# A decoder's first phase: the MLP's pre-activation products placed between a unit's transposes and outputs, its second product split around the output projection

## What was changed

In steps 1 to 3 (step 0 keeps its order):

- the first-layer product of hidden block 0 stands ahead of `transposes(0)`; that of block `u` + 1 stands between `transposes(u)` and `outputs(u)`. ACT stores block 0 between the exponentials of units 0 and 1, and block `u` + 1 at the end of its work on unit `u`;
- the first Silu stands on ACT ahead of the copy of unit 3's `probsT_a`, the second behind that copy, and the last two behind the copy of `oT`;
- the second layer's product is split: block 0 stands between `transposes(3)` and `outputs(3)`, block 1 ahead of the output projection, blocks 2 and 3 behind it. Each waits for its own Silu only. The sum goes to bank 1 in place of bank 3, and DVE reads it there.

```diff
--- before.py
+++ after.py
@@ -955,6 +955,23 @@
                             last = pe.matmul(bank[7][r, cols], vtok[0:WIN, b, c + 1, r], probsT_b[:, s, h * P:(h + 1) * P], start=False, stop=True)
                     last.then_inc(pv_a.sem, 1)
 
+                def pre_activation(k):
+                    if k > 0:
+                        pe.wait_ge(*z_copied.at(i, k))
+                    pe.matmul(bank[1][:], w1T[:, k * P:(k + 1) * P], xin[:, :, M:KW], start=True, stop=True).then_inc(zT_a.sem, 1)
+
+                def predict(k):
+                    if k == 0:
+                        pe.wait_ge(*z_copied.at(i, FC))
+                    pe.wait_ge(*hT_a.at(i, k + 1))
+                    last = pe.matmul(bank[1][:], w2T[:, k, :], hT[:, k, 0:T], start=(k == 0), stop=(k == FC - 1))
+                    if k == FC - 1:
+                        last.then_inc(pred_a.sem, 1)
+
+                def project():
+                    pe.wait_ge(*oT_copied.at(i))
+                    pe.matmul(bank[0][:], w["L0_attn_woT"][:], oT[:, 0:T], start=True, stop=True).then_inc(swa_ready.sem, 1)
+
                 scores(0)
 
                 if not is_first(i):
@@ -963,31 +980,38 @@
                 for u in range(nu):
                     if u + 2 < nu:
                         scores(u + 2)
+                    if not is_first(i) and u == 0:
+                        pre_activation(0)
                     transposes(u)
+                    if not is_first(i):
+                        if u + 1 < FC:
+                            pre_activation(u + 1)
+                        else:
+                            predict(0)
                     outputs(u)
-
-                    if u == 0:
-                        pe.wait_ge(load_w.sem, 16 * len(loads_w))
-                    elif u < FC:
-                        pe.wait_ge(*z_copied.at(i, u))
-                    if u < FC:
-                        pe.matmul(bank[1][:], w1T[:, u * P:(u + 1) * P], xin[:, :, M:KW], start=True, stop=True).then_inc(zT_a.sem, 1)
+                    if is_first(i) and u < FC:
+                        if u == 0:
+                            pe.wait_ge(load_w.sem, 16 * len(loads_w))
+                        pre_activation(u)
                 pe.wait_ge(*max_a.at(i))
 
-                pe.wait_ge(*oT_copied.at(i))
-                pe.matmul(bank[0][:], w["L0_attn_woT"][:], oT[:, 0:T], start=True, stop=True).then_inc(swa_ready.sem, 1)
+                if not is_first(i):
+                    predict(1)
+                project()
+                if not is_first(i):
+                    predict(2)
+                    predict(3)
                 if is_first(i):
                     pe.matmul(bank[2][:, 0:M], w["L0_attn_woT"][:], oT[:, T:T + M], start=True, stop=True).then_inc(swa_ready.sem, 1)
                     for k in range(FC):
                         last = pe.matmul(bank[1][:, M * (k + 1):M * (k + 2)], w1T[:, k * P:(k + 1) * P], xin[:, 0, 0:M], start=True, stop=True)
                     last.then_inc(zT_a.sem, 1)
-                pe.wait_ge(*hT_a.at(i))
-                for k in range(FC):
-                    last = pe.matmul(bank[3][:], w2T[:, k, :], hT[:, k, 0:T], start=(k == 0), stop=(k == FC - 1))
-                if is_first(i):
+                    pe.wait_ge(*hT_a.at(i))
+                    for k in range(FC):
+                        pe.matmul(bank[3][:], w2T[:, k, :], hT[:, k, 0:T], start=(k == 0), stop=(k == FC - 1))
                     for k in range(FC):
                         last = pe.matmul(bank[4][:, 0:M], w2T[:, k, :], hT[:, k, T:T + M], start=(k == 0), stop=(k == FC - 1))
-                last.then_inc(pred_a.sem, 1)
+                    last.then_inc(pred_a.sem, 1)
 
                 pe.wait_ge(*e_ready.at(i))
                 for c in range(NC):
@@ -1451,10 +1475,22 @@
                                               accum_out=stats[0:n, s, 8 + h:9 + h])
                     last.then_inc(exp_a.sem, 1)
 
+                def pre_activation(k):
+                    act.wait_ge(*zT_a.at(i, k + 1))
+                    act.activation(zs[:, k, 0:T], bank[1][:], ACT.Identity, bias=b1[:, k:k + 1]).then_inc(z_copied.sem, 1)
+
+                def silu(k):
+                    act.wait_ge(*z_copied.at(i, k + 1))
+                    act.activation(hT[:, k, 0:T], zs[:, k, 0:T], ACT.Silu).then_inc(hT_a.sem, 1)
+
                 exponentials(0)
+                if not is_first(i):
+                    pre_activation(0)
                 exponentials(1)
                 for u, (b, c) in enumerate(units[:nu]):
                     s = u % 2
+                    if not is_first(i) and u == FC - 1:
+                        silu(0)
                     act.wait_ge(*pT_a.at(i, u + 1))
                     if c is None:
                         act.copy(probsT_a[0:M, s].rearrange("p (h q) -> p h q", h=H0)[:, :, 0:M],
@@ -1463,16 +1499,18 @@
                         act.copy(probsT_a[:, s], bank[3][:]).then_inc(pTa_copied.sem, 1)
                     if u + 2 < nu:
                         exponentials(u + 2)
-                    if u < FC:
-                        act.wait_ge(*zT_a.at(i, u + 1))
-                        act.activation(zs[:, u, 0:T], bank[1][:], ACT.Identity, bias=b1[:, u:u + 1]).then_inc(z_copied.sem, 1)
+                    if is_first(i) and u < FC:
+                        pre_activation(u)
+                    elif not is_first(i) and u + 1 < FC:
+                        pre_activation(u + 1)
+                if not is_first(i):
+                    silu(1)
                 act.wait_ge(*pv_a.at(i))
                 act.copy(oT[:, 0:T], bank[7][:]).then_inc(oT_copied.sem, 1)
                 if is_first(i):
                     act.copy(oT[:, T:T + M], bank[1][:, 0:M]).then_inc(oT_copied.sem, 1)
-                act.wait_ge(*z_copied.at(i, FC))
-                for k in range(FC):
-                    act.activation(hT[:, k, 0:T], zs[:, k, 0:T], ACT.Silu).then_inc(hT_a.sem, 1)
+                for k in range(0 if is_first(i) else 2, FC):
+                    silu(k)
                 if is_first(i):
                     act.wait_ge(*zT_a.at(i))
                     for k in range(FC):
@@ -1759,7 +1797,7 @@
 
                 dve.wait_ge(*vT_copied.at(i))
                 dve.wait_ge(*pred_a.at(i))
-                last = dve.scalar_tensor_tensor(eT[:, 0:T], bank[3][:], b2[:, 0:1], vT_all[:, bass.ds(i * T, T)], ALU.add, ALU.subtract)
+                last = dve.scalar_tensor_tensor(eT[:, 0:T], bank[3 if is_first(i) else 1][:], b2[:, 0:1], vT_all[:, bass.ds(i * T, T)], ALU.add, ALU.subtract)
                 if is_first(i):
                     chain.link(dve.scalar_tensor_tensor(eT[:, T:T + M], bank[4][:, 0:M], b2[:, 0:1], vT_mem[:], ALU.add, ALU.subtract))
                     last = dve.tensor_scalar(eT[:, T:T + M], eT[:, T:T + M], float(B), None, ALU.mult)
```

## The computation

```python
B, S, D = x.shape                                   # 8, 256, 128
x_in = jnp.concatenate([pm, x], axis=1)             # 64 memory tokens in front
out_swa = _swa(x_in, wq, wk, wv, wo)                # windowed attention, 4 heads, window 64
k_flat, v_flat = x_in.reshape(-1, D), out_swa.reshape(-1, D)
def _mlp(w1, b1, w2, b2, x):
    return jax.nn.silu(x @ w1.T + b1) @ w2.T + b2
def loss_fn(params):
    return 0.5 * jnp.sum((_mlp(*params, k_flat) - v_flat) ** 2)
grads = jax.grad(loss_fn)((w1, b1, w2, b2))
upd = ...                                           # one step of descent
out_mem = _mlp(*upd, k_flat)
...                                                 # gates, cross attention, experts, second layer
```

## Where the time went without the edit

| what | value |
|---|---|
| runs (median; lowest; highest) | 993.28 us; 990.33 us; 1000.54 us |
| the profiled execution | 990.89 us, span 989.2 us |
| busy over the span: PE, DVE, ACT, POOL | 725.4, 535.5, 384.3, 161.8 us |
| mean granted clock of TensorE, of full speed | 0.859 |
| step 1, from L897 to the next L897 | 60.90 us |
| step 2, same | 54.81 us |
| step 3, from L897 to the start of the next stage | 56.33 us |

### Profiler output for the unedited kernel

How to read it: one execution, slowest core, us unless ns; L and a number is a source line. 1 busy time by engine, 2 the same in 40 slices (tenths; PEclk the granted TensorE clock), 3 DMA queues, 4 the chain that set the end, 5 groups by cost and what they waited for, 6 DMA issues and landing times.

```text
span 989.2 us, 13689 instructions
## 1 busy us (share of the span) xinstructions
PE 725.4 (73%) x4459; PEld 466.5 (47%) x4459; DVE 535.5 (54%) x1947; ACT 384.3 (39%) x892; POOL 161.8 (16%) x206
## 2 busy tenths in 40 slices
PE   5788696877739968977977944999257668666765
PEld 3445353443214654653654733888135436344442
DVE  3445264554337936936938630111245885877865
ACT  3624445263114633533541532323024354353533
POOL 9300000000201014014013013000421411311010
PEclk9897998998668988998995976999688789788887
DMA  7600000100221072063051001321110200200000
GB/s 213 189 11 11 1 22 0 28 26 0 59 52 55 7 90 65 0 86 74 0 70 32 2 6 56 84 57 50 40 43 1 54 11 2 54 12 12 0 12 11
DMA packets 49242, 39.47 MB, mean 40 GB/s; under 512 B 11233, under 2 KB 42657, under 8 KB 49186
## 3 DMA queue, kind: packets, MB, share of 16 engines
q1 hardware_dynamic: 47138, 34.62, 15.7%
q0 software_dynamic: 2048, 4.20, 1.6%
HBM read 27.20 MB, written 11.60 MB: 39 GB/s over the span
## 4 chain that ended last, share of the span: by engine, by line
PE 52%; DVE 25%; ACT 8%; issue 7%; DMA 4%; SPq 2%; POOL 1%; DVEq 0%; ACTq 0%; POOLq 0%
PE bank L1243 4%; PE bank L1232 4%; PE bank L1345 4%; DVE R L2177 4%; DMA q_stack<-parts_dram 3%; PE bank L1126 2%; PE bank L1129 2%; PE bank L1128 2%; PE bank L1139 2%; PE bank L986 2%; PE bank L918 2%; PE bank L1046 2%; PE bank L1098 2%; DVE bank L1895 2%; PE bank L1053 2%
## 5 line engine op out<-in xcount | busy, mean ns | idle before, releaser
L1895 DVE CUSTOM_DVE_ANT_0 bank<-bank,add_q 128x256 f32<-128x256 f32 x256 | 100.2, 456 | 30.3 <-PE bank L1098 18.0
L1558 ACT ACTIVATE pT<-bank 128x512 f32<-128x512 f32 x128 | 76.1, 597 | 72.9 <-PE bank L1129 70.6
L1345 PE MATMUL bank<-XT,kpad 128*128 128x256 f32 (+1 forms) x256 | 60.7, 368 | 16.1 <-DVE cT L2119 16.1
L1098 PE MATMUL bank<-k_stack,q_stack 96*128 96x256 bf16 x256 | 52.4, 303 | 26.9 <-DMA q_stack<-parts_dram 20.1
L1126 PE MATMUL bank<-q_stack,k_stack 96*128 96x256 bf16 x256 | 70.5, 275 | 1.9 <-DVE mx L1895 1.9
L1128 PE MATMUL bank<-add_k,ident_b 128*128 128x256 bf16 x256 | 70.8, 277 | 0.0
L1129 PE MATMUL bank<-neg_max,head_sel 96*128 96x256 bf16 x256 | 70.6, 276 | 0.0
L1345 PEld LDWEIGHTS bank<-XT,kpad 128*128 128x128 f32 x256 | 49.7, 216 | 26.4 <-DVE cT L2119 18.1
L2119 DVE TENSOR_TENSOR cT<-bank,decay 128x384 f32<-128x384 f32 x64 | 35.1, 554 | 48.3 <-POOL decay L868 28.9
L1583 ACT ACTIVATE he<-bank 128x324 f32<-128x324 f32 x64 | 28.2, 440 | 69.7 <-PE bank L1232 64.2
L868 POOL TENSOR_SCALAR_AFFINE_SELECT decay<-decay 128x256 f32<-128x256 f32 x64 | 26.8, 419 | 159.9 <-ACT decay L1652 159.9
(11 more groups left out here) (408 smaller groups left out, 1643.7 us busy)
## 6 DMA issues: line engine op xcount, KB each, us to landing
k_stack<-parts_dram SPq DMA_DIRECT2D x48, 64.0 KB
q_stack<-parts_dram SPq DMA_DIRECT2D x24, 128.0 KB, 7.8
expert_in<-no_rows SPq DMA_DIRECT2D x8, 324.0 KB, 4.1
rows<-expert_in SPq DMA_DIRECT2D x8, 324.0 KB
expert_out<-rows_y SPq DMA_DIRECT2D x8, 324.0 KB
moe_w<-in_L_ffn_w_dram SPq DMA_DIRECT2D x1, 2048.0 KB
parts_dram<-k_parts SPq DMA_DIRECT2D x4, 384.0 KB, 2.5
parts_dram<-q_parts SPq DMA_DIRECT2D x12, 128.0 KB, 1.7
```

The costliest lines, as they stand in the source:

```text
L1098: last = pe.matmul(q_bank(n)[:, c * S:(c + 1) * S], q_stack[:, h // 2, b * S + c * P:b * S + (c + 1) * P], k_stack[:, h // 2, h % 2, b * S ...
L1345: last = pe.matmul(c_bank(n)[:, lo:lo + width], kpad2[:, h, b * S + c * P:b * S + (c + 1) * P], XT[:, par, q0:q0 + width], start=True, sto ...
L1558: act.activation(pT[:, g % 2, j], k_bank(n)[:].rearrange("p (c q) -> p c q", c=QC), ACT.Exp).then_inc(exp_ready.sem, 1)
L1895: last = dve.tensor_tensor_reduce(sc, sc, add_q[:, b * QC + c, :], 1.0, 2.0 * NEG, ALU.add, ALU.max, mx[:, c, h:h + 1])
```

## A guess before measuring

Each step was taken as a chain of waits that no engine or DMA fills. Three steps at 7.3 us plus 3.1 for step 1's slow stretch gave 25.0 off the median 993.28: 968 us, range 961 to 981.

## On the chip

Change in run time: -2.8%.

| | before | changed |
|---|---|---|
| median of 4 runs beside each other | 991.81 us | 963.99 us |
| lowest to highest | 984.93 to 1000.54 us | 960.50 to 969.18 us |
| the profiled execution | 990.89 us | 964.80 us |
| steps 1, 2, 3 in it | 60.90, 54.81, 56.33 us | 49.80, 47.77, 49.38 us |

The ratio is 0.972 (95% interval 0.969 to 0.976): 27.8 us less between the medians, where 25.0 were forecast. A second measurement of the same changed kernel gave 964.07 us, ratio 0.972 (0.968 to 0.976).

A forecast was written before the change was run, and what follows sets the result against it.

The forecast's parts named there:

- Units 0 to 2: Step 2: first-layer products fit PE's waits; `transposes(2)` come about 0.5 us earlier, `transposes(3)` 1.1, waiting for normalise alone.
- Unit 3: Step 2: table load and first Silu hold the `probsT_a` copy, cutting the lead from 1.1 to 0.1 us at `outputs(3)`.
- some 0.7: Unit 3: the table load is not fully hidden; without it the step would be some 0.7 us shorter.
- The tail: From `outputs(3)` to the error: projection and second-layer blocks 1 to 3 without a wait; error 7.3 us earlier.
- The shares of the 7.3 us: Step's gain: 1.8 last first-layer product and copy, 1.3 load, 1.1 two Silus, 1.9 two products, rest TensorE's clock.
- two products beside other work: Tail: two second-layer products run beside other work, 1.9 us of a step's gain.
- Step 1's slow stretch: Step 1, `outputs(0)` to `outputs(1)`: lower clock goes, gaining 3.1 us more, with bounds 0 and 3.1.
- the slow stretch at the errors' products: Step 1: the lower clock at the errors' products might go as well, giving 962 us; not in the sum.
- moves up as it is: Behind the first phase: everything waits for its sums and moves earlier unchanged.
- The dearer switch: Rival: the table switch costs another 1.28 us in its new place, 3.8 in three steps, 972 us; chance 0.07.
- The swallowed gain: Rival: a load landing at a fixed time behind the first phase takes the gain, 993 us; chance 0.03.
- The slow tail: Rival: clock stays lower in the tail, five products 0.96 us longer each, 983 to 986 us; chance 0.13.

The follow-up runs named there:

- run 10: Changed kernel with the Silu table load moved ahead of the `zs` copy of block 3: 969.21 us, ratio 0.976.
- run 7: Changed kernel with the first Silu behind unit 3's copy and second-layer block 0 behind `outputs(3)`: 974.82 us, ratio 0.982.
- run 6: Changed kernel with a second table load (the exponentials' set) ahead of the one for Silu in unit 3: 974.72 us, ratio 0.982.
- run 9: run 8 plus one unused product between transposes and outputs of unit 2: 965.61 us, ratio 0.971.
- run 1: Changed kernel with only the first-layer products moved, Silus and second layer standing as before the change: 990.41 us, ratio 0.996.
- run 2: Changed kernel with only Silus and second layer moved, first-layer products staying behind the outputs: 987.30 us, ratio 0.996.
- run 4: run 1 plus unused products in unit 3 and around the projection: 977.69 us, ratio 0.984.
- run 8: Changed kernel with `zs` copies ahead of exponentials, last first-layer product ahead of `transposes(2)`, third Silu ahead of the `oT` copy: 963.56 us, ratio 0.972.
- run 11: run 10 plus two unused products ahead of the wait for the summed gradients: 961.29 us, ratio 0.967.
- run 3: Kernel before the change, real work in its old order, with unused products in PE's waits: 986.01 us, ratio 0.993.

## Review

### Why the prediction was right, point by point

Times are distances from the start of `scores(2)` in step 2.

| point | before | predicted | measured |
|---|---|---|---|
| `transposes(2)` | 12.33 | 11.85 | 11.88 |
| `transposes(3)` | 15.93 | 14.85 | 14.95 |
| `outputs(3)` | 17.84 | 17.75 | 18.15 |
| the error on DVE | 29.74 | 22.45 | 22.69 |
| the step's length | 54.81 | 47.5 | 47.77 |

**Units 0 to 2.** Right to 0.2 us. The products of blocks 0 to 2 went into PE's waits, and no product stands right ahead of `transposes(3)` any more. The prediction had them wait for normalise alone; in fact they start as `outputs(2)`, which block 3 held, let PE go (150.85), and normalise had ended 0.2 us earlier (150.65).

**Unit 3.** The mechanism was right and its size off by 0.4 us: the lead of 1.0 at `transposes(3)` was spent, and 0.3 more, so that `outputs(3)` came later than before and not 0.1 earlier. Three pieces of the chain above make it: the last `zs` ended at 15.04 and not at 14.85, the Silu took 0.64 for 0.55, and PE needed 0.14 after it, most of a wait that I had put into the range and not into the sum. The load's hold there, "some 0.7", was not measured as such: run 10 starts the load 1.4 us earlier, with the last `zs` behind it, and its step is 0.85 shorter.

**The tail.** Right in its order and its length: no wait from block 0 to the error, one Silu on the chain, all four blocks and the projection at the upper level. The shares of the 7.3 us were partly wrong. From `outputs(3)` to the error it is 7.4 us shorter. All four Silus left that stretch (2.20 us, not 1.1 for two), and so did the last first-layer product and its copy (1.76), the load (1.28) and the `oT` copy (0.47). Of "two products beside other work" nothing is left: four products stand on the chain as before, since the projection came onto it where block 0 left, and they take 3.64 us for 5.21, by the clock. The `outputs(3)` themselves are 0.3 us later.

**The clock.** Forecast at the upper level in unit 3 and the tail, and so it was; but the reason given for it, PE's longest pause of under 2.0 us, is not borne out, and that part was luck. In step 2 of the kernel before the projection ran at the lower level behind a pause of 1.25:

```profile
167.77 2.08 PE L978 MATMUL bank<-oT,w_L_attn_woT 128*128 128x512 f32 x2 [1.25 <-ACT oT L1470]
```

In run 7 it did so (1.91 us) behind pauses of 0.87 and 1.06, while run 6 passed 2.37 in step 2 at the upper level.

Step 1's slow stretch is gone: `outputs(0)` to `outputs(1)` take 97.95 - 93.60 = 4.35 us against 7.94, 3.1 more than step 2 won there, as put. Step 1 won 11.1 in all where 10.4 were summed; the slow stretch at the errors' products, which I had in the range alone, went as well (the clock of 118 to 128 us was 0.74 before, and is 1.00 from 92 us to the end of the step now).

**The sum.** 25.0 forecast, 25.1 measured in the steps of the profiles. That the two are so close is in part luck: steps 2 and 3 won 7.0 each for 7.3, and step 1 won 0.7 more than was summed, through the errors' products. The medians' 27.8 hold a rest that varies by more than the difference. The forecast of 968 us was 4 us high; 1.5 of that is the median of the kernel before, which a fourth run moved from 993.28 to 991.81. That everything behind the first phase "moves up as it is" was wrong: in the profiles the head won 5.8 us by the clock and what follows it lost 4.7.

**The rivals.** The dearer switch is out by run 6. The swallowed gain is out, though runs 9 and 10 lost theirs behind the phase in another way, by the clock. The slow tail did not come in the changed kernel, but runs 1, 2 and 7 show that it was closer than its 0.13 says: all three leave PE a wait more, or a longer one, than the change does, and the clock fell in each of them. (The chances of the cases add up to 0.99; the slow tail's 0.13 was halved and rounded up twice.) What I had not seen is that the parts of the change hold the clock for each other: my sum by parts (1.8, 1.3, 1.1, 1.9 and the clock) reads as if each could be had alone, and without products in the waits neither half could.

**Still open.** Why the rest differs by several us between kernels whose code there is the same is not explained as a whole. The head takes 20.5 to 22.1 us (the changed kernel twice, runs 4, 8 and 11) or 27.2 to 27.9 (the kernel before and all others); what stands behind it still differs, from 710.3 to 717.6 us. So the clock of the head accounts for 7.3 of the 8.6 us between run 10 and the changed kernel, but run 9, with the same slow head, is only 2.4 us over it. Why the clock fell in the head of run 10 and not in that of the changed kernel is open: PE's rows from 218 us to the drop are alike to 0.01 us. Open is also why it fell in step 2 of run 4 and not in its steps 1 and 3, and in steps 1 and 3 of run 6 and not in its step 2.

### What to carry to other kernels

Walk the chain of waits instruction by instruction with durations from the trace: here it gave every point of a step to 0.4 us. Then look at each wait that the new order leaves on PE: in runs 1, 2 and 8 a wait with no product in it went with a fall of the clock that gave back what the order had won. The length of the wait alone did not tell which ones (run 6). Judge the parts of such a change with the clock held, by unused products in the waits, and look at the granted clock in the stage that follows too.

### What the runs showed of the hardware that was not expected

Five single products with waits of 0.8 to 0.9 us ahead of them ran through at either level, 2.05 to 2.08 us each in run 10 and 1.10 to 1.13 in the changed kernel; the stretch around them, the same 34 instructions, took 27.93 us at 0.63 and 20.61 at 0.99. The same wait of 2.37 us on PE stood ahead of a fall of the clock in steps 1 and 3 of run 6 and left it at 1.00 in step 2. Products whose result is not used, put into PE's waits, gave more than they cost: 8.5 us in three steps (run 3) and 6.6 behind the phase (run 11 against run 10). An added table load cost 1.30 us, its own duration.
